# Layer 3's weight sums and sign functions moved inside layer 0 of a four-layer transformer kernel

**Trace summary.** The page is one execution under the profiler, slowest core; times in us unless marked ns, Lnnn a source line. Parts: engine busy times, 40 slices in busy tenths (PEclk is TensorE's granted clock), DMA queues, the critical chain, the costliest instruction groups (busy, mean ns, idle before and its releaser), DMA issues. The chain is left out here.

```text
span 373.4 us, 4502 instructions; the slowest of 8 cores (364.5 to 373.4 us)
## 1 busy us (share of the span) xinstructions
PE 327.0 (88%) x1530; PEld 188.5 (50%) x1530; DVE 256.7 (69%) x632; ACT 157.8 (42%) x280; POOL 113.0 (30%) x116
## 2 busy tenths in 40 slices
PE   8799699989996798796798978869899989989895
PEld 8357367665565456561223322545344855763344
DVE  2266646967986679487989988652776547977463
ACT  2353419248250276111556656307355226681212
POOL 3622313172542247604000000014084411049600
PEclk9898989999996999655889999998879999889999
DMA  6998995000101007841000000004000000000000
GB/s 160 285 303 239 289 291 193 29 13 2 43 2 42 1 0 223 192 93 30 2 1 0 5 1 0 2 0 169 0 2 1 2 0 0 2 0 0 3 0 29
DMA packets 17095, 24.72 MB, mean 66 GB/s; under 512 B 3920, under 2 KB 13088, under 8 KB 16928
## 3 DMA queue, kind: packets, MB, share of 16 engines
q1 hardware_dynamic: 17072, 24.43, 22.6%
HBM read 20.83 MB, written 3.54 MB: 65 GB/s over the span
## 5 line engine op out<-in xcount | busy, mean ns | idle before, releaser
L1286 ACT ACTIVATE l1b_PT<-banks 128x512 f32<-128x512 f32 (+1 forms) x44 | 33.3, 791 | 27.4 <-PE banks L1446 27.3
L464 PE MATMUL banks<-w_qkv,l_xnT 128*128 128x512 f32 x64 | 31.7, 641 | 2.2 <-ACT l_xnT L304 1.2
L1324 DVE TENSOR_REDUCE l_nmax<-banks 128x1 f32<-128x512 f32 x48 | 30.1, 683 | 1.8 <-PE banks L1434 1.8
L482 PE MATMUL banks<-l_proj,l_attnT 128*128 128x256 f32 x64 | 18.9, 460 | 5.0 <-ACT l_attnT L315 3.7
L1446 PE MATMUL banks<-l_KQ 99*128 99x512 bf16 x64 | 22.5, 412 | 0.4 <-ACT l1b_PT L1286 0.3
L2361 POOL TENSOR_TENSOR l_scaled<-l_X,l_source 128x512 f32<-128x512 f32 x14 | 15.9, 1167 | 22.2 <-ACT l_X L2389 21.6
L1434 PE MATMUL banks<-l_KQ 96*128 96x512 bf16 x48 | 20.1, 458 | 2.4 <-DVE l_nmax L1324 2.4
L464 PEld LDWEIGHTS banks<-w_qkv,l_xnT 128*128 128x128 f32 x64 | 12.5, 207 | 15.7 <-issue 12.8
L482 PEld LDWEIGHTS banks<-l_proj,l_attnT 128*128 128x128 f32 x64 | 14.7, 235 | 10.4 <-ACT l_attnT L315 4.6
L1338 DVE TENSOR_SCALAR_CACHE_REDUCE l1b_above<-l_gate,l1b_trial 128x256 f32<-128x256 f32 x45 | 19.2, 476 | 0.4
L1458 PE MATMUL banks<-l1b_PT,l1b_V 128*32 128x512 f32 x128 | 17.4, 615 | 0.0
(11 more groups left out here) (354 smaller groups left out, 804.4 us busy)
## 6 DMA issues: line engine op xcount, KB each, us to landing
w_qkv<-in_w_qkv SPq DMA_DIRECT2D x2, 768.0 KB, 8.0
x<-in_x SPq DMA_DIRECT2D x3, 512.0 KB, 11.1
w_ternary<-l_tern_out SPq DMA_DIRECT2D x4, 384.0 KB, 2.3
l_split<-l1a_parts SPq DMA_DIRECT2D x4, 384.0 KB, 3.7
l_KQ<-l_split SPq DMA_DIRECT2D x12, 128.0 KB, 3.5
l_w_raw<-in_w_up SPq DMA_DIRECT2D x2, 704.0 KB, 8.6
w_inner<-in_w_in SPq DMA_DIRECT2D x1, 1344.0 KB, 10.2
l_raw<-in_w_gate_up SPq DMA_DIRECT2D x2, 512.0 KB, 13.1
```

Of the source, the lines that this page charges most:

```text
L464: last = nc.tensor.matmul(ps[kv_bank(b, t)][:, :], xnT[:, c, t * P:(t + 1) * P], w.qkv[:, c, C:3 * C], start=(c == 0), stop=(c == CT - 1))
L482: last = nc.tensor.matmul(ps[6 + t // 2][:, t % 2 * C:(t % 2 + 1) * C], attnT[:, c, t * P:(t + 1) * P], proj[:, c, :], start=False, stop=( ...
L1286: nc.scalar.activation(PT[:, first:first + size, :], source, ACT.Exp, scale=SCALE).then_inc(p_ready, 1)
L1324: nc.vector.tensor_reduce(nmax[:, H % 2, tile:tile + 1], ring_bank(TILE, n)[:, :], axis=AX.X, op=ALU.max, negate=True).then_inc(smax_read, 1)
```

**Old kernel.**

| | before |
|---|---|
| time, median of 3 | 376.93 us |
| profiled execution: time, span of its slowest core | 375.15 us, 373.4 us |
| TensorE (PE) busy | 327.0 us, 88% of the span |
| VectorE (DVE) busy | 256.7 us, 69% |
| ScalarE (ACT) busy | 157.8 us, 42% |
| GpSimd (POOL) busy | 113.0 us, 30% |
| mean granted TensorE clock, cores 0-3, cores 4-7 | 0.909, 0.921 |

**Computes.**

```python
def _L0_attn_ref(x, w_qkv, w_proj, b_proj):      # x is already normalised
    q = relu(q); k = relu(k)                      # 8 heads of 32
    vk = jnp.einsum('bhen,bhdn->bhed', v_pad, k)  # v_pad: a row of ones added
    out = jnp.einsum('bhed,bhdn->bhen', vk, q)
    out = out[:, :, :-1] / (out[:, :, -1:] + EPS)
    return out @ w_proj.T + b_proj

def _L3_ffn_ref(x, w1, w2, w3):
    def _quantize(w):
        gamma = jnp.mean(jnp.abs(w))
        return jnp.clip(jnp.round(w / (gamma + EPS)), -1.0, 1.0)
    hidden = sigmoid(x @ _quantize(w1).T) * (x @ _quantize(w2).T)
    return hidden @ _quantize(w3).T
```

**Patch.** The sums and the sign functions of layer 3's slices move to other places and other rounds on ScalarE: slices 0 and 1 are summed in round 1, slice 2 in round 2; slice 0 is compared in round 2, slices 1 and 2 in round 3, all of it behind the evictions of keys and values and ahead of those of the queries. The totals and inverses follow: rounds 1 (two columns at once) and 2, none in round 3. GpSimd's sum of the signs moves behind `add_bias` and ahead of its wait for layer 2's ternary set. The signs get two buffers, the sums of absolute values write into the second of them, and layer 2's `down` tile shares `out`, with the wait for its store moved ahead. The raw slices are loaded ahead of layer 1's weights and no longer between those of layers 1 and 2.

```diff
-        MEANS_AT = (1, 2, 3)
+        SUMS_AT, COMPARED_AT = {1: (0, 1), 2: (2,)}, {2: (0,), 3: (1, 2)}
...
         # GpSimd, round b
                 invert(b + 1)
                 if b + 1 < B:
                     add_bias(b + 1)
+                for n in COMPARED_AT.get(b, ()):
+                    means.add_signs(pool, n)
+                if b + 1 < B:
                     pool.wait_ge(groups.tern_ready, b + 1)
                     groups.round_set(pool, b + 1)
-                if b in MEANS_AT:
-                    means.add_signs(pool, MEANS_AT.index(b))
...
         # ScalarE, round b, behind keys_values(b, (2, 3))
+                for n in COMPARED_AT.get(b, ()):
+                    means.compare(act, n)
+                for n in SUMS_AT.get(b, ()):
+                    means.sum(act, n)
                 for h in range(CT):
                     act.wait_ge(q_made, b * CT + (h + 1))
                     nc.scalar.activation(qT[:, h, :], ...)
                 normalise(b + 1)
-                if b in MEANS_AT:
-                    means.compare(act, MEANS_AT.index(b))
                 if b + 1 < B:
                     copy_turned(b + 1)
                     ...
-                if b + 1 in MEANS_AT:
-                    means.sum(act, MEANS_AT.index(b + 1))
...
         # VectorE, round b
-                if b in MEANS_AT:
-                    means.invert(dve, own, ps[3], MEANS_AT.index(b))
+                if b in SUMS_AT:
+                    means.invert(dve, ps[3], SUMS_AT[b])
...
         # TensorE, round b
-                if b in MEANS_AT:
-                    means.add_totals(pe, ps[3], MEANS_AT.index(b))
+                for n in SUMS_AT.get(b, ()):
+                    means.add_totals(pe, ps[3], n)
...
     # TernaryGroups.compare and finish
-        v, scale, up, down, wb = ..., self.down[:, :, :], self.wb[:, :, :]
+        v, scale, up, down, wb = ..., self.out[:, :, :], self.wb[:, :, :]
         dve.wait_ge(self.rounded, b + 1)
         dve.wait_ge(self.scaled, (b + 1) * len(self.STEPS))
+        if b:
+            dve.wait_ge(self.tern_stored, b * 16)
...
     # TernaryMeans
-        self.above = sb("w3_above", [P, FT * C], BF16)
-        self.below = sb("w3_below", [P, FT * C], BF16)
+        self.above = sb("w3_above", [P, 2, FT * C], BF16)
+        self.below = sb("w3_below", [P, 2, FT * C], BF16)
...
     # load_all
+            load_last(sp)
             for group in ("w1", "w2", "w3"):
-                if group == "w2":
-                    load_last(sp)
                 for tile, view in loads[group]:
                     sp.dma_start(tile[:], view).then_inc(sems[group], 16)
```

More of the change, by code:

```diff
@@ L537, in _ @@
                 pe.wait_ge(groups.scaled, (b + 1) * len(groups.STEPS))
-                if b in MEANS_AT:
-                    pe.wait_ge(means.total_read, MEANS_AT.index(b) + 1)
+                if b in SUMS_AT:
+                    pe.wait_ge(means.total_read, SUMS_AT[b][-1] + 1)
                 for t in range(TT):
@@ L1594, in __init__ @@
         shape = [P, self.SET, S]
-        self.wb, self.size, self.scale, self.up, self.down, self.out = (
-            sb("tern_" + n, shape, BF16) for n in ("wb", "size", "scale", "up", "down", "out"))
+        self.wb, self.size, self.scale, self.up, self.out = (
+            sb("tern_" + n, shape, BF16) for n in ("wb", "size", "scale", "up", "out"))
         self.group = sb("group", [P, P], BF16)
@@ L1663, in compare @@
     def compare(self, dve, own, b):
-        v, scale, up, down, wb = self.k.nc.vector, self.scale[:, :, :], self.up[:, :, :], self.down[:, :, :], self.wb[:, :, :]
+        v, scale, up, down, wb = self.k.nc.vector, self.scale[:, :, :], self.up[:, :, :], self.out[:, :, :], self.wb[:, :, :]
         dve.wait_ge(self.rounded, b + 1)
         dve.wait_ge(self.scaled, (b + 1) * len(self.STEPS))
+        if b:
+            dve.wait_ge(self.tern_stored, b * 16)
         v.scalar_tensor_tensor(up, scale, self.HALF, wb, ALU.mult, ALU.is_lt)
@@ L1675, in finish @@
         own.link(v.tensor_tensor(up, up, scale, ALU.mult))
-        if b:
-            dve.wait_ge(self.tern_stored, b * 16)
         own.link(v.tensor_tensor(up, up, wb, ALU.subtract))
@@ L2134, in __init__ @@
         self.raw = sb("w3_raw", [P, self.SLICES, FT * C])
-        self.size = sb("w3_size", [P, FT * C], BF16)
-        self.above = sb("w3_above", [P, FT * C], BF16)
-        self.below = sb("w3_below", [P, FT * C], BF16)
-        self.total = sb("w3_total", [P, 1])
-        self.inverse = sb("w3_inverse", [P, 1])
+        self.above = sb("w3_above", [P, 2, FT * C], BF16)
+        self.below = sb("w3_below", [P, 2, FT * C], BF16)
+        self.total = sb("w3_total", [P, self.SLICES])
+        self.inverse = sb("w3_inverse", [P, self.SLICES])
         self.half = sb("w3_half", [P, 2])
@@ L2170, in sum, with invert @@
         act.wait_ge(self.raw_loaded[n], 16 * (1 if n < 2 else 2))
-        self.k.nc.scalar.activation(self.size[:, :], self.raw[:, n, :], ACT.Abs,
-                                    accum_out=self.total[:, :]).then_inc(self.summed, 1)
+        junk = (self.above, self.below)[n % 2] if n < 2 else self.above
+        self.k.nc.scalar.activation(junk[:, 1, :], self.raw[:, n, :], ACT.Abs,
+                                    accum_out=self.total[:, n:n + 1]).then_inc(self.summed, 1)
     def add_totals(self, pe, bank, n):
         pe.wait_ge(self.summed, n + 1)
-        self.k.nc.tensor.matmul(bank[:, 0:1], self.k.ones[:, :], self.total[:, :], start=True,
+        self.k.nc.tensor.matmul(bank[:, n:n + 1], self.k.ones[:, :], self.total[:, n:n + 1], start=True,
                                 stop=True).then_inc(self.total_made, 1)
-    def invert(self, dve, own, bank, n):
+    def invert(self, dve, bank, sets):
         v = self.k.nc.vector
[L2182 to L2187, removed]
+        first, end = sets[0], sets[-1] + 1
+        mine = self.inverse[:, first:end]
+        dve.wait_ge(self.total_made, end)
+        v.tensor_scalar(mine, bank[:, first:end], 1.0 / (FF * C), 1e-8, ALU.mult, ALU.add).then_inc(self.total_read, len(sets))
+        dve.wait_ge(self.total_read, end)
+        v.reciprocal(mine, mine).then_inc(self.inverse_ready, len(sets))
     def compare(self, act, n):
@@ L2192, in compare @@
         act.wait_ge(self.inverse_ready, n + 1)
-        if n:
-            act.wait_ge(self.signs_added, n)
+        if n >= 2:
+            act.wait_ge(self.signs_added, n - 1)
         for side, out in enumerate((self.above, self.below)):
-            self.k.nc.scalar.activation(out[:, :], self.raw[:, n, :], ACT.Sign, bias=self.half[:, side:side + 1],
-                                        scale=self.inverse[:, :]).then_inc(self.signs_made, 1)
+            self.k.nc.scalar.activation(out[:, n % 2, :], self.raw[:, n, :], ACT.Sign, bias=self.half[:, side:side + 1],
+                                        scale=self.inverse[:, n:n + 1]).then_inc(self.signs_made, 1)
     def add_signs(self, pool, n):
         pool.wait_ge(self.signs_made, 2 * n + 2)
-        self.k.nc.gpsimd.tensor_tensor(self.k.w3.signs[:, n, :], self.above[:, :], self.below[:, :],
+        self.k.nc.gpsimd.tensor_tensor(self.k.w3.signs[:, n, :], self.above[:, n % 2, :], self.below[:, n % 2, :],
                                        ALU.add).then_inc(self.signs_added, 1)
```

**Outcome.** The edit hardly moved the run time (+0.45%).

The changed kernel takes 377.75 us (median of 22 runs, 376.09 to 388.06), the kernel before 376.13 us (22 runs). The ratio is 1.0045, with a 95% interval of 1.0024 to 1.0067: slower by about 1.7 us, where 8 us less were forecast. A repeat on one chip gave 1.0044 (1.0016 to 1.0072).

What follows compares the result with a forecast made beforehand. TensorE was taken to bound layer 0, held up once a round each by ScalarE, VectorE and GpSimd. Gains of 3.7 and 1.2 + 1.4 + 1.7 = 4.3 us make 8.0: 376.9 - 8.0 = 368.9 us, range 365.5 to 372.5.

Steps and rivals of the forecast that it cites:

- Nothing of size is added.: Whole change: same instructions but fewer inversions; round 3's sign functions fit ScalarE's wait, GpSimd's two sums follow the inverse root.
- the forecast's own gains of round 1: Layer 0, round 1: 3.7 us from ScalarE's first sum moved, 0.53 us from sign functions ahead of the next input's copy.
- The stall at round 1's start: Layer 0, round 1: TensorE idles 3.73 us while ScalarE's sum awaits its raw slice; nearly all goes, 3.7 us.
- this 1.7 us: Layer 0, after the 3.73 us idle: clock of 0.66 for 5 us costs 1.7 us; possible return counted as zero.
- The gaps of rounds 1 and 2: Layer 0, TensorE idle: sign functions delay input copies, 0.53 and 0.64 us; GpSimd's sum delays round 2's normalised input, 1.42 us.
- The tail of round 3: Layer 0's end: GpSimd's sum ahead of the inverse root delays the tail on VectorE's compare; 1.70 us to be gained.
- The strongest way to a slower kernel: Denser TensorE draws low clock into full-speed stretch: 30 us at 0.66 cost 10.2 us, 379.1 us total; slower: 0.03.

Runs made afterwards that it cites:

- side-by-side run: Unedited changed kernel, and it with layer 2's lower compare in its own tile, against the kernel before on another chip: ratios 1.0044 and 0.995, medians 377.66 and 376.06 us.

**Why the prediction was wrong.**

**The main cause.** The change lets the lower compare of layer 2's ternary weights write into the tile that the last store still reads, and so moves VectorE's wait for that store ahead of the compare. The first store is issued behind all weight loads and lands at about 65.5 us. VectorE, which the change brings to round 2's compare about 5 us earlier, waited there 0.4 to 7.6 us on the eight cores, 4.6 us on the mean; TensorE idled behind it and then ran its projection at a lower clock, 6.19 us for 3.62 us. The stage grew from 22.9 to 29.4 us. With a tile of its own put back and nothing else of substance, the stage took 23.1 and not 31.0 us on cores 0 to 3 of one chip, layer 0 ended there at 115.5 and not 123.7 us, and these cores' spans fell from 372.2 to 363.8 us. The time of the slowest core fell by 1.6 us only, from 377.66 to 376.06 us, since cores 4 to 7, at a lower clock, kept little of the gain; the kernel before took 376.21 us there. So the wait is the main cause of the slower time, and taking it away alone does not bring the 8 us that were forecast.

**"Nothing of size is added."** This is the step that failed. The forecast took the change to move work about and to add nothing else. It counted instructions, and their number was indeed the same. It passed over a wait that changed places: the diff shows `tern_stored` moved from the finish to the compare, and the kernel before tells when that store lands (issued at 55.1 us, landing 9.3 us later, so at 64.4 us). By the forecast's own gains of round 1 (3.7 and 0.5 us) the compare of round 2, at 65.2 us before, would start at about 61 us: ahead of that landing. Both numbers were there to be read. With the shared tile alone put into the kernel before, VectorE waited 0.6 us on the mean: the wait costs little until the rest of the change works.

**The stall at round 1's start, 3.7 us.** The forecast was that ScalarE's wait for a raw weight slice would no longer hold up the first projection. Right in mechanism: TensorE's idle time ahead of the first projection (3.73 us on the profiled core, 0 to 5.8 us on the eight) is gone. It was worth more, 5.0 us on the mean of the cores, because the low clock behind the idle time went too: the projection took 3.62 us where it had taken 5.41 us. The forecast had named this 1.7 us and left it at zero.

**The gaps of rounds 1 and 2, 1.2 + 1.4 us.** These were TensorE's waits for the turned and for the normalised input. Right. TensorE runs through them in the changed kernel; the stage to round 3's update took 22.5 us for 24.7 us, 2.2 us less, for the 1.42 + 0.64 = 2.1 us of the two gaps of round 2. The 0.53 us of round 1 lie in the stage that lost. Taking the sum of signs out of GpSimd's way to the inverse root did what was said.

**The tail of round 3, 1.7 us.** The forecast was that VectorE would no longer wait there for the inverse root. Wrong in sign: 1.3 us were lost. The forecast read GpSimd's sums as free once they stand behind the inverse root. They then run from 103.4 to 109.5 us, beside VectorE's shift and its columns of the state, and each holds one of these to its own end: 1.93 and 2.93 us for 0.15 and 0.23 us. With the two sums left out these took 0.15 and 0.22 us and layer 0 ended 4.9 us earlier, 118.7 for 123.5 us; the last stage took 19.4 us, 5.5 us less than with them. That is also 4.2 us less than before the change, but the kernel before had a sum of signs in that stage too, so how much of it is the forecast gain is not shown. The price could be read before the change: there an instruction on four columns took 1.14 us beside GpSimd's sum of signs and 0.17 us without it, and ended with the sum.

The Trainium skill, page "SBUF — State Buffer", section "Who interferes with whom", says that VectorE and GpSimd share one pair of ports which one instruction holds for its whole length, against VectorE instructions with two SBUF inputs, where GpSimd's reads SBUF, or in a two-port mode. By that rule the shift, with both inputs in SBUF, is held, and so is the column product if it ran in a two-port mode; the trace agrees with both (4.5 us in all), and with the product of `head` and the state out of PSUM between them, which has one SBUF input and took its usual 0.28 us. Which mode the column product ran in no run shows.

**The clock.** The strongest way to a slower kernel was said to be a denser TensorE that draws a low clock into the stretch that ran at full speed. On cores 0 to 3 it did not come: from 77 to 105 us the changed kernel was granted 1.00 on the slowest of them, and the clock fell where TensorE had been idle, 0.59 from 71 to 77 us behind 5.6 us of idle time, so there it multiplied the other losses. On cores 4 to 7 it came in part: from 50 to 60 us the changed kernel was granted 0.81 on all four, with TensorE busy for 9.9 us or more of the 10, where the kernel before had 0.89 to 1.00. Core 5 shows what that costs: it waited 0.4 us for the store, and the stage to round 2's update still took 24.5 us, for 22.9 us before, with 4.34 us for eight matmuls of the queries that took 3.60 us before. With the tile of its own put back, cores 4 to 7 had 0.86 from 70 to 90 us as well, and their stage to round 3's update took 25.5 us. A denser TensorE goes with it but is not enough: on two other chips the kernel with its own tile was granted 1.00 from 50 to 60 us on all eight cores, TensorE being as busy. What decides it was not isolated.

**The remainder.** Layer 0 accounts for 0.6 us of the loss on the mean of the cores; the mean span grew by 1.2 us in the two profiles (370.7 to 371.9 us), and the slowest core's time by 1.7 us. On the chip of the side-by-side run the changed kernel's mean clock was 0.008 lower on cores 0 to 3 than that of the kernel before. What in the later layers makes up the rest was not isolated. Nor was the new order of the loads run by itself; with it kept and the tile given back, the large loss of layer 0 was gone.

**What to carry to other kernels.**

When a change frees time ahead of an instruction, look at every wait that this instruction will now meet earlier, and above all at one that the same change moves: a semaphore that was always long set is only as harmless as the lateness of the engine that waits on it. A tile shared to save memory turns a store's landing into a condition of the next write, so ask when the first store lands, not the typical one: here 7.9 us after an issue that itself stood behind 13 us of weight loads, against 2.3 us for the later ones. Work given to GpSimd "off the path" is not off the path while VectorE has short instructions to run beside it. And where a change closes TensorE's gaps, read the granted clock of every core and not of the profiled one alone: here, with the wait taken away, four cores kept the gain and four lost most of it.

**What the runs showed of the hardware.**

- Two VectorE instructions on four columns took 1.93 and 2.93 us beside GpSimd's sums (3.07 us each) and ended within 0.1 us of them; without the sums they took 0.15 and 0.22 us. In round 2 VectorE's cast of the turned input took 1.26 us and the next compare 2.27 us beside GpSimd's bias and sum of signs, against 0.69 and 1.76 us elsewhere. Beside a GpSimd memset of 2.66 us the cast took 3.64 us.
- Behind 5.6 us of idle time TensorE's 16 projection matmuls took 6.19 us at a granted clock of 0.59, against 3.62 us in round 1.
- With TensorE busy throughout, cores 4 to 7 of the changed kernel were granted 0.81 from 50 to 60 us, and eight matmuls took 4.34 us for 3.60 us; on two other chips the kernel with a tile of its own had 1.00 there.
- A store of 384 KB waited 12.9 us for its turn in the issuing queue behind weight loads, and one load's issue alone took 5.57 us there. The Trainium skill, page "DMA: Bandwidth & Descriptors", section "Issuing engines are not separate DMA queues", says that issuing from several engines saves only the issuing engine's time, which is usually small beside the transfer. For the store itself the trace agrees, 0.44 us of issuing against 7.9 us to its landing; what it stood behind is the issuing of the loads ahead of it. No run here issued the store from another engine.
